# Denominators and output projections of an attention kernel placed two key tiles later

**Profile.** One profiled execution on the slowest core, in us unless ns is written; L12 is line 12 of the kernel. 1 busy time (PEld: TensorE's weight loads), 2 busy tenths in 40 slices (PEclk: granted clock), 3 DMA queues, 4 the chain that ended last, 5 costly groups with the idle time before them and its releaser, 6 DMA issues.

```text
span 1386.7 us, 18201 instructions
## 1 busy us (share of the span) xinstructions
PE 1289.9 (93%) x7172; PEld 707.1 (51%) x7172; DVE 946.9 (68%) x1255; ACT 616.2 (44%) x769; POOL 983.2 (71%) x449
## 2 busy tenths in 40 slices
PE   6999999999999999999999999999999888899459
PEld 4555545554555455555555455455454343467338
DVE  5666667666766677666766676666766886677982
ACT  5444444444444444444444444444444334346860
POOL 6377787778787887788778877887878677601440
PEclk8999999999999999999999999999999999999769
DMA  4000000000000000000000000000001000000001
GB/s 124 8 5 1 1 12 5 1 1 11 7 1 1 2 16 1 2 1 16 1 1 1 16 1 1 1 12 5 1 2 46 5 1 1 2 23 1 0 0 61
DMA packets 24433, 13.69 MB, mean 10 GB/s; under 512 B 13978, under 2 KB 24092, under 8 KB 24348
## 3 DMA queue, kind: packets, MB, share of 16 engines
q1 hardware_dynamic: 24348, 12.53, 3.2%
HBM read 10.29 MB, written 2.10 MB: 9 GB/s over the span
## 4 chain that ended last, share of the span: by engine, by line
PE 63%; DVE 30%; ACT 3%; issue 2%; SPq 1%; DMA 0%; POOLq 0%; POOL 0%; DVEq 0%
PE scores L1209 19%; PE desk L1209 16%; PE ob L1209 16%; DVE mx L840 12%; PE mb L1209 11%; DVE desk L898 8%; DVE o_sb L901 3%; DVE lanes L1039 1%; DVE xacc L874 1%; PE desk L1290 1%; DVE gate L1128 0%; DVE w_nat L923 0%; DMA w_q<-in_L_xattn_Wq 0%; ACT scores L776 0%; ACT gate L782 0%
## 5 line engine op out<-in xcount | busy, mean ns | idle before, releaser
L472 POOL TENSOR_TENSOR psum_p<-psum_p,ring 128x1024 f32<-128x1024 f32 (+1 forms) x350 | 834.1, 2383 | 151.9 <-ACT ring L682 118.2
L840 DVE TENSOR_REDUCE mx<-mb 128x2 f32<-128x804 f32 (+1 forms) x502 | 498.5, 993 | 289.2 <-PE mb L1209 289.1
L682 ACT ACTIVATE ring<-scores 128x1024 f32<-128x1024 f32 (+1 forms) x416 | 403.8, 1022 | 389.2 <-PE scores L1209 388.8
L1209 PE MATMUL ob<-ring,v_pair 128*64 128x512 f32 (+1 forms) x1664 | 405.6, 606 | 0.1
L1209 PE MATMUL mb<-k_hi,q_hi 64*128 64x402 f32 (+1 forms) x1004 | 216.7, 427 | 34.9 <-DVE mx L840 26.0
L1209 PEld LDWEIGHTS mb<-k_hi,q_hi 64*128 64x128 f32 x1004 | 94.5, 184 | 259.7 <-DVE mx L840 163.7
L1209 PEld LDWEIGHTS ob<-ring,v_pair 128*64 128x64 f32 (+1 forms) x1664 | 103.3, 136 | 176.4 <-issue 144.2
L1209 PE MATMUL scores<-q_hi,d_hi 64*128 64x512 f32 (+1 forms) x832 | 165.4, 393 | 0.0
L1209 PE MATMUL scores<-q_hi,d_lo 64*128 64x512 f32 (+1 forms) x832 | 164.7, 391 | 0.0
L1209 PE MATMUL scores<-q_lo,d_hi 64*128 64x512 f32 (+1 forms) x832 | 164.4, 390 | 0.0
L468 POOL TENSOR_TENSOR psum_p<-ring 128x1024 f32<-128x1024 f32 x32 | 75.7, 2367 | 95.2 <-issue 71.0
(11 more groups left out here) (216 smaller groups left out, 1176.5 us busy)
## 6 DMA issues: line engine op xcount, KB each, us to landing
xacc<-in_x SPq DMA_DIRECT2D x4, 512.0 KB, 6.5
v_pair<-in_ctx SPq DMA_DIRECT2D x2, 768.0 KB
out<-xacc SPq DMA_DIRECT2D x3, 512.0 KB, 2.9
w_k<-in_L_xattn_Wk SPq DMA_DIRECT2D x16, 64.0 KB, 2.0
w_q<-in_L_xattn_Wq SPq DMA_DIRECT2D x16, 64.0 KB, 2.1
w_v<-in_L_xattn_Wv SPq DMA_DIRECT2D x16, 64.0 KB, 2.1
w_o<-in_L_xattn_Wo SPq DMA_DIRECT2D x8, 128.0 KB, 2.1
shift<-nmT SPq DMA_DIRECT2D x64, 2.0 KB
```

The lines of the kernel that those rows point to most:

```text
L472: nc.gpsimd.tensor_tensor(acc, acc, ring[0:rows, i % RING, :], ALU.add).then_inc(added, 1)
L682: nc.scalar.activation(ring[0:rows, i % RING, :], sc[i % 2][0:rows, :], ACT.Exp, scale=SCALE)\
L840: nc.vector.tensor_reduce(mx[:, :, j, u], bank[:, :, 0:MPIECES[u][1]], AX.X, ALU.max)\
L1209: return nc.tensor.matmul(out_, lhsT, rhs, start=start, stop=stop, skip_group_check=onto)
```

**Timings so far.**

| What | Value |
| --- | --- |
| median of 3 runs | 1390.65 us (1389.42 to 1394.08) |
| the profiled execution | 1388.88 us, its span 1386.7 us |
| TensorE matmul (PE) busy | 1289.9 us, 93% |
| TensorE weight load (PEld) busy | 707.1 us, 51% |
| GpSimd (POOL) busy | 983.2 us, 71% |
| VectorE (DVE) busy | 946.9 us, 68% |
| ScalarE (ACT) busy | 616.2 us, 44% |
| mean granted TensorE clock | 0.978 |

**Computes.**

```python
# x: 2048 x 256, ctx: 1601 x 256, H = 16, D = 64
Q = einsum('bsm,hmd->bhsd', layernorm(x), Wq)
K = einsum('bsm,hmd->bhsd', ctx, Wk)
V = einsum('bsm,hmd->bhsd', ctx, Wv)
A = softmax(einsum('bhsd,bhtd->bhst', Q, K) / sqrt(64))
O = einsum('bhst,bhtd->bhsd', A, V)          # heads side by side: 2048 x 1024
x = x + tanh(g_xattn) * (O @ Wo)
# then x + tanh(g_ffn) * ffn(layernorm(x)), with quantised weights and activations
```

**Change tried.** Five tables change. The denominators and both output projections of a chunk come two key tiles later, and so do the next pair's keys and queries; values and the transposes of the maxima stay. In the last pair, the transposes of the feed-forward weights (TURNED_AT) take places that are still free.

```diff
-TURNED_AT = [36, 37, 38, 39, 48, 49, 50, 51]
+TURNED_AT = [37, 38, 39, 40, 47, 49, 50, 51]
...
-D_AT, OA_AT, OB_AT, T_AT = (2, 14), (6, 18), (8, 20), (9, 21)
-PREP_AT = {0: "V3+", 7: "V0", 10: "K0", 12: "K1", 19: "V1", 22: "K2", 24: "K3",
-           26: "Q0", 33: "V2", 36: "Q1", 38: "Q2", 48: "Q3"}
+D_AT, OA_AT, OB_AT, T_AT = (4, 16), (8, 20), (10, 22), (9, 21)
+PREP_AT = {0: "V3+", 7: "V0", 12: "K0", 14: "K1", 19: "V1", 24: "K2", 26: "K3",
+           28: "Q0", 33: "V2", 38: "Q1", 40: "Q2", 50: "Q3"}
```

**Estimate beforehand.** TensorE was taken to bound the attention stage. Four slots in eight pairs, 32 at 1.5 us, make about 49 us; perhaps 2 us more and a few back give about +48 us, 1439 us, range 1418 to 1456.

**Outcome.**

| | before | after |
| --- | --- | --- |
| median | 1390.04 us (4 runs) | 1446.34 us (4 runs, 1442.14 to 1450.57) |
| the profiled execution, its span | 1388.88, 1386.7 us | 1450.57, 1448.4 us |
| PE busy in the span | 1289.9 us, 93% | 1310.2 us, 90% |
| mean granted TensorE clock | 0.978 | 0.956 |

The account below looks back on a forecast made before the run.

Parts of the forecast that it names:

- The empty slot: At double steps 3, 9, 16, 22 of each pair, the output projection is paid later: about 1.0 us a slot.
- The delayed maximum: In the emptied double steps, the normalisation's last two quarters spread the units to about 2.1 us from 1.54: 0.55 us.
- The value projections: A value projection that now waits for the normalisation's last quarter adds perhaps 2 us.
- The clock: The prediction names no granted clock; its sum of about +48 us has no term for it.
- The last pair: There VectorE is loaded anyway; with evener desk use it gives back a few us.
- The other side: Spreading out pieces ends the desk bank's own waits, ending at about 1385 us; faster by over 0.3% given 0.04.

**Why the prediction had the right cause and place, and what its sum left out.**

The main cause of the 56 us is shown. A maximum unit is a TensorE product into the bank mb and VectorE's maximum over it; two to four are issued in a double step, which is two key tiles, and all share that one bank. The change takes the output projection out from between the second and third maximum unit in four double steps of each pair, and TensorE then waits there for VectorE's maximum, 1.65 us a time. Two runs bear this out from both sides. Emptying the same slots in the kernel before, by issuing that projection behind the third unit and moving nothing else, took it from 1389.05 to 1424.88 us. Moving the maximum units on by one double step in the changed kernel, so that an output projection stands between the second and third again, brought it from 1446.34 to 1405.39 us.

- **The empty slot.** The prediction put its cost at the projection's own 1.0 us, which is paid later. With the slots emptied alone, five of the eight pairs, in the middle of the stage, took 737.17 us instead of 715.92: 1.06 us for each of 20 slots. This term was right.
- **The delayed maximum.** It said that the last two quarters of the normalisation, now in the same double steps, would spread the second and third unit from 1.54 to about 2.1 us. The trace of the kernel after has 2.10 us, with 1.65 us of idle TensorE; with the slots emptied and the normalisation left in its place the wait was 1.09 us, so this term is about 0.56 us a slot. No run delayed the maximum alone. Together the two terms made 1.5 us a slot, 6.0 us a pair; in the five middle pairs idle TensorE grew by 30.7 us, 6.1 us a pair.
- **The value projections.** It gave about 2 us to their wait behind the normalisation. In the five middle pairs of the changed kernel TensorE's matmuls waited for it once, 0.4 us. Once the maximum units were moved along, the wait was 1.0 us in 15 of 15 places; with units and value projections both moved, the kernel took 1391.57 us, 2.5 us above the kernel before. Moving the value projections alone made the changed kernel 16 us slower, 1462.06 us, because they fill the gap behind a fourth unit, where TensorE then waited 1.09 us. The prediction, and what was expected of that run, saw only what the projection waits for and not what it covers.
- **The clock.** This is the step that failed: the sum priced every wait as if the work behind it ran as fast as before. Behind a 1.65 us wait the granted clock was found at 0.50 (1.2 GHz), and eight value matmuls lasted 3.10 us instead of 1.94. Each of the 20 stretches of a chunk's length in the five middle pairs holds one such wait; in 10 of them the mean clock was 0.95 or 0.96, where before all were at 1.00. Busy time grew there by 11.1 us for the same 4082 matmuls, 2.2 us a pair, a quarter of those pairs' loss of 41.9 us. The Trainium skill, page "TensorE: Matmul & The Clock Gate", section "What's actually happening", says that the gate follows how busy the array has recently been; the trace agrees in so far as 0.50 was granted after a wait and 1.00 again after a stretch of dense matmuls, but ten waits of the same length left the mean at 1.00.
- **The last pair.** It was said to give back a few us. There idle TensorE grew by only 1.0 us (from 17.9 to 18.9); VectorE has the weight quantisation to do there, and TensorE waited 17.1 us for its maxima already before (18.4 after). But busy time grew by 4.8 us at a clock of 0.92 instead of 0.97, so that the pair gave almost nothing back: it took 123.59 us instead of 117.74.

That the forecast of 1439 us lies only 7 us under the median of 1446.34 is in part luck, as two errors run against each other. In the profiled executions the span grew by 61.7 us: TensorE's idle time by 41.4 us, less than the 48 us of the sum, mainly because the last pair gained hardly any waits, and its busy time, for the same 7172 matmuls at a mean clock of 0.956 instead of 0.978, by 20.3 us, for which the sum had nothing.

The other side, that spreading out the desk pieces would end the desk bank's own waits, had little to win. The prediction bounded it by 21.1 us, but those are TensorE's waits for maxima, at the bank mb. TensorE's own waits ahead of pieces in the desk bank were 4.7 us over the same stretch of the kernel before (200 to 1180 us):

```profile
PE desk L1290 <- DVE xacc L874: 2.5, 13, 0.2
...
PE desk L1265 <- DVE w_hl L882: 2.2, 1, 2.2
```

With the maximum units and value projections placed to match, the later places came to 1391.57 us, a ratio of 1.0017.

Not settled: why the last pair became 8 us shorter with units and values both moved (109.78 us against 117.74), and which waits bring the clock down.

**What to carry to other kernels.**

When two engines hand one buffer back and forth, the unrelated work that stands between two uses of it in the producer's order is part of the schedule: before moving such a piece, write down which wait it covers, and move the units whose wait it covers along with it. An uncovered wait of TensorE can cost twice, as idle time and as slower matmuls behind it: here waits of 1.65 us did so in half of the places, waits of 1.09 us in none. The Trainium skill, page "Perfetto Trace Analysis", section "Matmuls", advises rotating independent matmul groups through different PSUM banks so that evacuation and matmuls overlap; here the units share the one bank mb, and the overlap comes from pieces placed between them: without one TensorE waited 1.09 us. No run here gave the units a second bank.

**What the runs showed of the hardware.**

Not every short wait lowers the clock, and waits of one length do so or not. In the five middle pairs, with the slots emptied alone, the waits were 1.09 us and all 20 chunk stretches kept a granted clock of 1.00; with the whole change they were 1.64 to 1.66 us in all 20 slots, and 10 of 20 stretches fell to 0.95 or 0.96, not always the same slot of a pair. The fall came behind the wait and not in it: 1.00 from 710.41 to 712.13 us, which holds the wait, and 0.50 from 714 to 716 us, when TensorE was busy throughout. With the value projections of the changed kernel moved as well, and the maximum units not, the waits in the slots were again 1.64 or 1.65 us, and the mean fell to 0.96 in the same two of four chunk stretches of each pair, those with a four-unit double step.
